# Reordering the last head pair and the node features of a graph transformer layer: weight parts ahead of the queries, an x tile loaded ahead of a store, magnitude sums in twos

**Profile.** How to read it: one execution, slowest core, us unless ns; L and a number is a source line. 1 busy time by engine, 2 the same in 40 slices (tenths; PEclk the granted TensorE clock), 3 DMA queues, 4 the chain that set the end, 5 groups by cost and what they waited for, 6 DMA issues and landing times. The chain is left out here.

```text
span 1265.8 us, 19476 instructions
## 1 busy us (share of the span) xinstructions
PE 1195.0 (94%) x6857; PEld 1046.7 (83%) x6857; DVE 756.3 (60%) x1244; ACT 706.0 (56%) x1069; POOL 338.1 (27%) x296
## 2 busy tenths in 40 slices
PE   6999899999999999999888897999989998999997
PEld 3555589999999999999776676999988887887884
DVE  7978815566565656556663585777754222556646
ACT  8266628777777777787754443332344332455543
POOL 1500004232424333242111110366654332211100
PEclk9999998999999999999999998999997999999999
DMA  8001130020120202020525563533344232712003
GB/s 218 10 20 30 41 85 1 1 70 20 50 70 0 70 0 70 0 70 1 186 66 169 161 209 107 168 94 94 90 143 131 72 98 66 230 34 58 29 13 98
DMA packets 72194, 99.41 MB, mean 79 GB/s; under 512 B 27241, under 2 KB 52165, under 8 KB 71631
## 3 DMA queue, kind: packets, MB, share of 16 engines
q1 hardware_dynamic: 68684, 86.11, 23.8%
q0 software_dynamic: 3456, 12.58, 3.1%
HBM read 77.04 MB, written 21.63 MB: 78 GB/s over the span
## 5 line engine op out<-in xcount | busy, mean ns | idle before, releaser
L1001 POOL TENSOR_TENSOR cos_sin_lo<-cos_sin,cos_sin_hi 125x1024 fp32r<-125x1024 f32 (+1 forms) x40 | 95.7, 2392 | 252.1 <-ACT cos_sin_hi L1113 252.1
L485 PE MATMUL p_cnt<-hot_s,hot_d 125*125 125x418 bf16 x540 | 113.4, 360 | 1.8 <-DVE hot_d L418 1.8
L416 DVE TENSOR_SCALAR hot_s<-iota_h,ends 125x1250 bf16<-125x1250 f16 x180 | 97.6, 542 | 14.1 <-PE p_cnt L485 12.1
L485 PEld LDWEIGHTS p_cnt<-hot_s,hot_d 125*125 125x125 bf16 x540 | 62.9, 139 | 51.5 <-DVE hot_d L418 41.0
L1472 PE MATMUL pairs_and_h<-x,mix_hi_v 128*128 128x416 f32 (+1 forms) x384 | 105.2, 355 | 0.0
L1472 PE MATMUL pairs_and_h<-x,mix_hi_q 128*128 128x416 f32 (+1 forms) x384 | 105.1, 355 | 0.0
L1576 PE MATMUL pairs_and_h<-x,xt_hi 128*125 128x512 f32 x320 | 104.0, 407 | 0.0
L1472 PE MATMUL pairs_and_h<-x,mix_hi_k 128*128 128x416 f32 (+1 forms) x384 | 103.9, 352 | 0.0
L737 PE MATMUL rows_in_psum<-h_hi,a_lo 125*125 125x342 f32 x300 | 96.5, 322 | 2.8 <-DVE a_lo L681 2.8
L737 PE MATMUL rows_in_psum<-h_lo,a_hi 125*125 125x342 f32 x300 | 96.6, 322 | 0.0
L737 PE MATMUL rows_in_psum<-h_hi,a_hi 125*125 125x342 f32 x300 | 96.3, 321 | 0.0
(11 more groups left out here) (298 smaller groups left out, 3092.8 us busy)
## 6 DMA issues: line engine op xcount, KB each, us to landing
x_in<-in_x_dram SPq DMA_DIRECT2D x30, 448.0 KB
attn_dram<-attn_t SPq DMA_DIRECT2D x8, 625.0 KB, 4.1
at_in<-attn_dram SPq DMA_DIRECT2D x10, 500.0 KB, 4.5
x_rows<-in_x_dram SPq DMA_DIRECT2D x10, 448.0 KB
x_in<-gnn_dram SPq DMA_DIRECT2D x10, 448.0 KB
out_dram<-rows SPq DMA_DIRECT2D x10, 448.0 KB
mix_in_v<-in_L_mix_wv_dram SPq DMA_DIRECT2D x8, 512.0 KB, 6.1
mix_in_k<-in_L_mix_wk_dram SPq DMA_DIRECT2D x8, 512.0 KB, 4.8
```

The costliest lines, as they stand in the source:

```text
L416: dve.tensor_scalar(hot_s[:, j, :], iota_h[:], ends[:, at, 0:1].rearrange("p a b -> p (a b)"), None, ALU.is_equal)
L485: last = pe.matmul(p_cnt[0:T, t % 2, n, 0:w], hot_d[:, j, 0:T], hot_s[:, j, a:a + w], start=False, stop=False)
L1001: pool.tensor_tensor(full(cs_lo, k), full(cs, k), f32(full(cs_hi, k)), ALU.subtract).then_inc(s_cslo[0], 1)
```

**Old kernel.**

| | before |
|---|---|
| median of 3 runs, us | 1267.78 (1263.15 to 1268.75) |
| profiled execution, us | 1267.62 |
| its span, us; mean granted clock | 1265.8; 0.977 |
| PE busy, us (share) | 1195.0 (94%) |
| DVE busy | 756.3 (60%) |
| ACT busy | 706.0 (56%) |
| POOL busy | 338.1 (27%) |

**Task.**

```python
xn = _layernorm(x)
# graph attention
h = xn @ W                                   # 1250 x 1024 @ 1024 x 1024
al, ar = h @ a[0, :d], h @ a[0, d:]
e = exp(-leaky_relu(al[src] + ar[dst], 0.1))
...
# linear attention, per head of 64: x2 = layer_norm(xn)
q, k, v = x2 @ wq + bq, x2 @ wk + bk, x2 @ wv + bv
qp, kp = fourier(q), fourier(k)              # cos and sin of a projection to 128
kv = einsum('blhm,blhd->bhmd', kp, v)
attn = einsum('blhm,bhmd->blhd', qp, kv) @ wo + bo
...
# ternary feed-forward: for each of w_gate, w_up, w_down
scale = 1.0 / clip(mean(abs(w)), 1e-5)
wq = clip(round(w * scale), -1, 1) / scale
```

**Patch.** In the last pair, ACT and DVE make parts 2 and 3 of W before the last third of the queries (`keep_run(QUERY, j, 2)`) and no longer behind it; DVE also does `low_of_w(5)` ahead of `add_kv` and `low_of_w(7)` ahead of `phases(j, 8)`. SP issues the load of x tile 4 as soon as tile 2 has been transposed, ahead of the store of the last pair's attention. ACT sums the magnitudes two pieces at a time between the steps of tiles 2 to 4, where before it took two after tile 1, five after tile 2 and five after tile 3. On POOL the loads of pieces 4 and 5 move ahead of some memsets, and the memset of ones moves from behind the load of piece 5 to behind that of piece 9; on PE the total of the magnitudes comes at the second step of tile 5 rather than the fifth. No arithmetic is added or taken away.

```diff
--- before.py
+++ after.py
@@ -805,7 +805,6 @@
 
 
         PIECES = 12
-        MAGNITUDES_AT = {3: range(2, 7), 4: range(7, 12)}
         TERNARY_AT = {5: range(0, 3), 6: range(3, 6), 7: range(6, 9), 8: range(9, 12)}
         TURNS_AT = ((0, 1), (0, 6), (1, 3))
         LAST_PAIR = PAIRS - 1
@@ -977,9 +976,11 @@
                 load_w(k)
             lows_done(sp, 4)
             core.move(sp, a_lr, inp["L0_gnn_a"].to_broadcast([T, 2 * D]), s_a)
+            sp.wait_ge(s_xt, 3)
+            core.load_x(sp, 4, 0)
             store(LAST_PAIR)
             for i in range(4, NT + 3):
-                if i < NT + 2:
+                if 4 < i < NT + 2:
                     sp.wait_ge(s_xt, i - 1)
                     core.load_x(sp, i % NT, i % 2)
                 for n in TERNARY_AT.get(i - 4, ()):
@@ -1033,7 +1034,7 @@
             load_piece(0)
             load_piece(1)
             keep_lo(LAST_PAIR, 8)
-            for n in range(2, 4):
+            for n in range(2, 6):
                 pool.wait_ge(s_mag, n - 1)
                 load_piece(n)
 
@@ -1043,10 +1044,10 @@
             lows_done(pool, 7)
             pool.memset(f32(h_lo[:, :, D:]), 0.0).then_inc(s_ones, 1)
             pool.tensor_copy(core.ident_b[:], core.ident[:]).then_inc(s_ib, 1)
-            for n in range(4, PIECES + 2):
+            for n in range(6, PIECES + 2):
                 pool.wait_ge(s_mag, n - 1)
                 load_piece(n)
-                if n == 5:
+                if n == 9:
                     pool.wait_ge(core.attention_stored, 16 * PAIRS)
                     pool.memset(ones, 1.0).then_inc(s_ones, 1)
             for n in range(PIECES - 2):
@@ -1227,9 +1228,9 @@
             keep_hi(j, 4)
             sines(j, 5)
             gnn_w_high(2)
-            keep_run(QUERY, j, 2)
             gnn_w_high(3)
             keep_hi(j, 5)
+            keep_run(QUERY, j, 2)
             gnn_w_high(4)
             sines(j, 6)
             gnn_w_high(5)
@@ -1249,14 +1250,28 @@
             sines(j, 9)
             keep_hi(j, 9)
             keep_attention(j, 2)
+            def magnitudes(*pieces):
+                for n in pieces:
+                    magnitude(n)
+
             keep_xt_hi(2)
+            magnitudes(0, 1)
             keep_attention(j, 3)
             keep_h_hi(1)
             normalise(3)
-            magnitude(0)
-            magnitude(1)
+            magnitudes(2, 3)
             keep_attention(j, 4)
-            for i in range(3, NT + 1):
+            keep_xt_hi(3)
+            magnitudes(4, 5)
+            normalise(4)
+            keep_h_hi(2)
+            magnitudes(6, 7)
+            keep_xt_hi(4)
+            normalise(5)
+            magnitudes(8, 9)
+            keep_h_hi(3)
+            magnitudes(10, 11)
+            for i in range(5, NT + 1):
                 if i < NT:
                     keep_xt_hi(i)
                 if i + 1 < NT:
@@ -1264,8 +1279,6 @@
                 for n in TERNARY_AT.get(i - 2, ()):
                     keep_turned(n)
                 keep_h_hi(i - 1)
-                for n in MAGNITUDES_AT.get(i, ()):
-                    magnitude(n)
 
         @block.vector
         def _(dve):
@@ -1416,22 +1429,20 @@
             phases(j, 4)
             keep_lo(j, 3)
             phases(j, 5)
-            low_of_w(0)
-            low_of_w(1)
+            for n in range(4):
+                low_of_w(n)
+            phases(j, 6)
+            keep_lo(j, 5)
             keep_run(QUERY, j, 2)
-            low_of_w(2)
-            phases(j, 6)
-            low_of_w(3)
-            keep_lo(j, 5)
             low_of_w(4)
             copy_kv(j)
             phases(j, 7)
+            low_of_w(5)
             add_kv(j)
             keep_kv(j)
-            low_of_w(5)
             low_of_w(6)
+            low_of_w(7)
             phases(j, 8)
-            low_of_w(7)
             add_attention(j, 0)
             keep_lo(j, 7)
             phases(j, 9)
@@ -1610,7 +1621,7 @@
                     for k in range(K8):
                         if (n, k) in at:
                             turn(at[n, k])
-                        if (i, n, k) == (5, 0, half):
+                        if (i, n, k) == (5, 0, 1):
                             total_of_magnitudes()
                         last = matmuls(i, n, k)
                 last.then_inc(s_h, 1)
```

**Outcome.** New time over old: 0.9859, so faster.

The changed kernel took 1248.01 us (median of 4 runs, 1246.54 to 1251.52) against 1266.85 us before (4 runs, 1263.15 to 1268.75). That is 18.8 us less. The ratio is 0.9859, with a 95% interval of 0.9828 to 0.989: a small gain, about 1.4%, but clear of the spread of the runs. The forecast was 1252 us with a range of 1246 to 1259.

What follows compares the result with a forecast made beforehand. The prediction took PE as the bound between 600 and 780 us, through its waits and lower clock. Its terms, 4.5 + 8.5 + 2.8, made about 16 us off, giving 1252 us, range 1246 to 1259.

Steps and rivals of the forecast that it cites:

- PE binds, so its waits are what can be won: Between 600 and 780 us PE works nearly without a break; its waits and the lower clock behind them can be won.
- In the last pair, parts 2 and 3 of W come in time, and parts 4, 5 and 7 bind instead, for 1 to 2 us each: 4.5 us off: Last pair: W ahead of the queries' last third cuts PE's waits for low parts of W; 4.5 us, lower clock included.
- PE's waits of 3.3 and 5.3 us in the node features vanish: 8.5 us: Node features: earlier load and sums in twos end waits for normalised tile 4 and low halves of transposed tiles; 8.5 us.
- The clock gives 2.5 to 3 us more: Node features: clock granted at 0.83 and 0.90 should stay full with PE fed; 2.5 to 3 us, summed as 2.8.
- The gains add up: Last pair and node features: 4.5 + 8.5 + 2.8, about 16 us; later tiles, bound by PE, take nothing back.
- ACT gets all sums done long before tile 5 needs the total: Node features: ACT finishes all twelve magnitude sums long before tile 5 needs their total; no separate size given.
- The way to the other side, sums that hold the normalising of tile 4 and the splits: Node features: slower piece loads make sums hold tile 4's normalising and splits of tiles 4 and 5, moving waits; 1270 us.

Runs made afterwards that it cites:

- the series of 13: The kernel before, unchanged, timed again alongside the follow-up experiments: 1267.38 us, 13 runs, 1263.36 to 1278.77 us.

**Why the prediction was right.**

The main cause of the gain (18.8 us between the medians; between the two traces, 18.0 us in the stretches that the change touches) is the place of ACT's magnitude sums, and of it, the waits for their loads. Before, five sums stood in a row ahead of the split of the next tile of x, with two slots for the weight pieces, so a load past the second was issued only when an earlier sum had freed its slot. In the first five ACT stood 4.63 and 2.93 us for such loads, in the second five 3.99 and 3.17 us, and two short waits besides. That made ACT's round, from the split of one tile to the split of the next, 16.3 us where PE needs 12.0 us, and for two tiles PE was held to it. ACT's timeline of the kernel before shows the end of each five and the splits behind them:

```profile
694.44 1.06 ACT L1138 ACTIVATE below<-f_in 128x1024 bf16<-128x1024 f32 x1 [2.93 <-DMA f_in<-in_L_ffn_w_up_dram]
...
695.50 0.98 ACT L1150 ACTIVATE xt_hi<-pairs_and_h 128x1000 fp32r<-128x1000 f32 x1
...
710.70 1.06 ACT L1138 ACTIVATE below<-f_in 128x1024 bf16<-128x1024 f32 x1 [3.17 <-DMA f_in<-in_L_ffn_w_down_dram]
...
711.76 0.98 ACT L1150 ACTIVATE xt_hi<-pairs_and_h 128x1000 fp32r<-128x1000 f32 x1
```

With the sums alone put back to their old places, tiles 3 to 7 took 52.1 us instead of 42.8 us, and the kernel 1258.58 us instead of 1248.01 us; with the sums at their old places but the loads of ten pieces left out, it was 42.8 us and 1248.79 us again. These 9.3 us are about half of the gain. Behind them come the early load of x tile 4 (with it alone put back, 5.2 us more in the trace) and the order in the last pair (3.9 us more in the trace with it alone put back).

The steps of the prediction, one by one:

- **PE binds, so its waits are what can be won.** Right. PE is busy for 94% of the span before and 95% after, and the 60.0 us from the transposes of tile 7 to the first matmul of the next stage are the same in all six traces, so all that was won ahead of it stayed won.
- **In the last pair, parts 2 and 3 of W come in time, and parts 4, 5 and 7 bind instead, for 1 to 2 us each: 4.5 us off.** Right in kind. PE waited 1.70, 1.85 and 0.40 us for parts 4, 5 and 7, where it had waited 2.69, 3.14 and 1.22 us for parts 2, 5 and 7. The stretch became 5.74 us shorter between the two traces, but with only this order put back it became 3.87 us longer; the 1.9 us between are a lower clock (0.83 from 630 to 650 us) in the one profiled execution of the kernel before, which the kernel with the old order did not show. The 4.5 us, which were to include some of this clock, lie between the two.
- **PE's waits of 3.3 and 5.3 us in the node features vanish: 8.5 us.** Right: none of them is left. The load of x tile 4 was issued at 650.9 us where it had been issued at 673.7 us, and normalising tile 4 waited for no load. The Trainium skill, "DMA: Bandwidth & Descriptors", section "Rules for kernel authors", says to issue a DMA early and wait on its semaphore late; this trace agrees, with 3.3 us of PE's wait gone for one load that moved.
- **The clock gives 2.5 to 3 us more.** Too small as a term, and no cause of its own. Beyond the waits, PE's slower work from tile 3 to tile 7 was worth 3.8 us (12.28 less 8.49 us of waits). Added to the waits it gives the right sum, but a full clock alone would have won most of it only as a longer wait. Where ACT sets the pace, a slower PE only waits less: from the transposes of tile 4 to those of tile 5 it took 16.56 us at a granted clock of 0.83 to 0.93 with a wait of 2.67 us before, and 16.72 us with a wait of 4.52 us where the clock was full until the wait, in the kernel with the old order of sums. The right term for the two tiles is ACT's round less PE's, 4.50 + 4.25 = 8.75 us, and for the load 3.46 us; they make the 12.2 us without an estimate of the clock. The clock did cost time where PE alone set the pace: with the load of tile 4 put back, the next tile took 13.6 instead of 12.1 us, with no wait in it, at 0.83 from 670 to 680 us.
- **The gains add up.** Nearly. The three put back one at a time cost 3.9, 5.2 and 9.3 us, 18.3 us in the traces (7.0, 6.3 and 10.6 us between medians whose runs spread over 5 to 7 us, so the shares rest on one trace each); the two in the node features make 14.5 us against 12.3 us for both. Each is worth less while the other's cost is still there: with the old sums the early load gave 3.0 us (55.07 to 52.08), as ACT's round began earlier but was as long.
- **ACT gets all sums done long before tile 5 needs the total.** In time, but not long before. The eleventh and twelfth sum still waited 1.14 and 4.56 us for their loads; the twelfth was done at 691.77 us, and PE took the total at 695.76 us, 4.0 us later. The nearer need, which the prediction did not name here, was the split behind the last sum: the split of tile 5 followed at 691.67 us, its low half on DVE ended at 693.89 us, and PE needed it at 694.20 us. There was 0.3 us between them.
- **The way to the other side, sums that hold the normalising of tile 4 and the splits.** It did not come, but by little. In the changed kernel the sums waited 0.86, 2.12, 0.96, 0.68, 1.10, 1.14 and 4.56 us for their loads, all in time that ACT had free before PE's next need. The Trainium skill, "Perfetto Trace Analysis", section "Tensor Engine Instruction (MATMUL, LD_WEIGHTS)", states that ACT, DVE and GPSIMD take their work strictly in order; the traces agree, as every split stood behind the sum written ahead of it.

The forecast of 16 us missed the 18.0 us of the traces by 2 us: in the last pair 5.7 instead of 4.5 us, in the node features 12.3 instead of 11.3 us. Of the first, 1.9 us was the chance of one execution's clock; the second is the clock term, 2.8 us where PE's slower work came to 3.8 us. Without that chance the last pair would have given 3.9 us and the whole 16.2 us. That this is so near 16 is luck in part, as a term somewhat too large there and one too small here cancel. Which waits were to go, and why, the prediction had right.

These lines of ACT's timeline in the changed kernel show the narrowest place, the twelfth sum and the split behind it; the line of DVE gives the low half that PE needs, the line of PE the total:

```profile
690.61 1.06 ACT L1139 ACTIVATE below<-f_in 128x1024 bf16<-128x1024 f32 x1 [4.56 <-DMA f_in<-in_L_ffn_w_down_dram]
...
691.67 0.99 ACT L1151 ACTIVATE xt_hi<-pairs_and_h 128x1000 fp32r<-128x1000 f32 x1
...
692.69 1.20 DVE L1357 TENSOR_TENSOR xt_lo<-pairs_and_h,xt_hi 128x1000 fp32r<-128x1000 f32 x1 [5.26 <-ACT xt_hi L1151]
...
695.76 0.29 PE L1614 MATMUL pairs_and_h<-magnitude_sums,attn_t 128*128 128x12 f32 x2
```

**What to carry to other kernels.**

A side task that waits for loads through a small number of slots should be dealt out between the steps of an in-order engine, no more pieces at once than there are slots: here twelve sums of 1.25 us cost 9.3 us in fives, and in twos PE waited for none of them. When one engine waits for another's round, take the difference of the two rounds as the price (8.75 us for two tiles here, of which the waits showed 5.2 us). The waiting engine's slow clock is no gain to be had by itself there, since a faster engine only waits longer. And after such a change look at how much is left before the next need (0.3 us here), because the view of waits does not show it.

**What the runs showed of the hardware.**

Almost the same waits did not bring the same clock. In the last pair, waits of 1.56, 2.69, 3.14 and 1.22 us went with a granted clock of 0.83 in both stretches from 630 to 650 us in the trace of the kernel before, and waits of 1.56, 2.68, 0.90, 3.13 and 1.22 us with 1.00 in that of the kernel with only the last pair's order put back. Up to there the two kernels have the same order of work on every engine. PE's speed there, between the levels of 1.2 and 2.4 GHz, was worth 1.9 us of 47.8 us. A single trace can thus credit a change with a clock that another execution of the same order gets without it; the runs of one kernel spread over 5 to 7 us here, and over 15 us in the series of 13.
